# Flow attention ahead of two local-attention layers: eight scans joined into one, ScalarE's order, and the order of the first loads

**Profiler page.** The page is one execution under the profiler, slowest core; times in us unless marked ns, Lnnn a source line. Parts: engine busy times, 40 slices in busy tenths (PEclk is TensorE's granted clock), DMA queues, the critical chain, the costliest instruction groups (busy, mean ns, idle before and its releaser), DMA issues.

```text
span 1862.1 us, 36732 instructions
## 1 busy us (share of the span) xinstructions
PE 1744.9 (94%) x13690; PEld 1484.1 (80%) x13690; DVE 1391.7 (75%) x3800; ACT 955.2 (51%) x2120; POOL 494.3 (27%) x511
## 2 busy tenths in 40 slices
PE   4899999995799999999999998999999999999997
PEld 3788888874688888888888887888888888888875
DVE  3799898975677777777777777777777777777772
ACT  1344444431455655566556664555566556655562
POOL 1122222222222222222332231223222332333221
PEclk8799899987789999999999999999999999999998
DMA  6100000002010000000000011100000000000000
GB/s 192 33 13 13 13 13 13 13 12 66 4 36 6 4 4 5 5 4 4 4 4 6 4 50 47 43 23 15 22 16 15 15 16 22 16 15 15 22 16 24
DMA packets 46193, 40.16 MB, mean 22 GB/s; under 512 B 11260, under 2 KB 44048, under 8 KB 46016
## 3 DMA queue, kind: packets, MB, share of 16 engines
q1 hardware_dynamic: 44928, 36.76, 6.4%
q10 hardware_dynamic: 1088, 1.05, 0.2%
HBM read 25.22 MB, written 8.39 MB: 18 GB/s over the span
## 4 chain that ended last, share of the span: by engine, by line
PE 60%; DVE 8%; issue 5%; ACT 1%; POOL 1%; DMA 0%; POOLq 0%; DVEq 0%; SPq 0%
PE psum L1103 12%; PE psum L1181 12%; PE psum L1191 9%; PE psum L1129 7%; PE psum L1157 6%; PE psum L1164 6%; PE psum L1136 3%; PE psum L1119 2%; PE psum L1143 2%; DVE t L1488 1%; DVE t L1489 1%; DVE kT L1517 1%; DVE r_wide L1552 1%; DVE hid L1595 1%; ACT gate L1398 1%
## 5 line engine op out<-in xcount | busy, mean ns | idle before, releaser
L1370 ACT ACTIVATE probs<-probs,nmax,rn 128x256 f32<-128x256 f32 x512 | 300.4, 589 | 136.6 <-DVE nmax L1537 136.6
L1710 POOL TENSOR_TENSOR rn<-ss,mhalf 128x8 f32<-128x8 f32 x64 | 162.5, 2539 | 711.9 <-DVE ss L1502 711.9
L1103 PE MATMUL psum<-wqkv,hT 128*128 128x512 f32 x1152 | 304.1, 409 | 4.8 <-DVE hT L1468 4.8
L1181 PE MATMUL psum<-h2T,w 128*128 128x256 f32 (+1 forms) x2112 | 284.8, 289 | 1.4 <-DVE h2T L1589 1.4
L1181 PEld LDWEIGHTS psum<-h2T,w 128*128 128x128 f32 (+1 forms) x2112 | 260.9, 188 | 8.6 <-issue 5.3
L1103 PEld LDWEIGHTS psum<-wqkv,hT 128*128 128x128 f32 x1152 | 210.6, 192 | 57.3 <-issue 10.6
L1529 DVE CUSTOM_DVE_ANT_0 probs<-psum,mask 128x256 f32<-128x256 f32 x512 | 195.8, 420 | 44.3 <-PE psum L1129 44.2
L1595 DVE SCALAR_TENSOR_TENSOR hid<-psum,b,gate 128x256 f32<-128x256 f32 x192 | 92.5, 482 | 167.6 <-ACT gate L1398 167.6
L1191 PE MATMUL psum<-w,hid 128*128 128x256 f32 (+1 forms) x768 | 193.6, 397 | 1.2 <-DVE hid L1595 1.2
L1398 ACT ACTIVATE gate<-psum,b 128x256 f32<-128x256 f32 x192 | 91.1, 475 | 197.8 <-PE psum L1181 188.3
L1191 PEld LDWEIGHTS psum<-w,hid 128*128 128x128 f32 (+1 forms) x768 | 136.0, 190 | 57.0 <-issue 42.1
(11 more groups left out here) (149 smaller groups left out, 3154.4 us busy)
## 6 DMA issues: line engine op xcount, KB each, us to landing
raw<-in_wqkv SPq DMA_DIRECT2D x3, 1536.0 KB, 7.2
x<-in_x SPq DMA_DIRECT2D x32, 128.0 KB, 2.1
tab<-in_tables SPq DMA_DIRECT2D x2, 2048.0 KB, 10.8
x_scratch<-f_x SPq DMA_DIRECT2D x16, 256.0 KB, 2.1
x1t<-x_scratch SPq DMA_DIRECT2D x16, 256.0 KB, 4.0
out<-x SPq DMA_DIRECT2D x16, 256.0 KB, 3.7
hs<-x SPq DMA_DIRECT2D x64, 63.5 KB
raw<-in_w SPq DMA_DIRECT2D x4, 640.0 KB, 5.5
```

What stands on the lines that cost most here:

```text
L1103: mm = nc.tensor.matmul(psum[:, bank, :], hT[:, b, a, c, 1 - c:1 - c + P], wqkv[:, m, c, j * INNER:(j + 1) * INNER], start=(n == 0), stop= ...
L1181: mm = nc.tensor.matmul(psum[0:n, UP_BANK[r], g * 256:(g + 1) * 256], w1[:, m, c, f0:f0 + n], h2T[:, a, c, :], start=(k == 0), stop=(k == 5))
L1370: a = nc.scalar.activation(one, one, ACT.Exp, bias=nmax[:, h:h + 1], scale=rn[:, b, h:h + 1], accum_out=psm[:, h:h + 1])
L1710: nc.gpsimd.tensor_tensor(rn[:, b, HEADS:2 * HEADS], ss[:, b, HEADS:2 * HEADS], mhalf[:, 0:HEADS], ALU.pow).then_inc(rnorm_k, 1)
```

**Starting point.**

- median of 3 runs (range): 1871.57 us (1869.86 to 1872.58)
- profiled execution, span in it: 1864.04 us, 1862.1 us
- mean granted clock of the span: 0.953 of full speed
- busy: TensorE, VectorE, ScalarE, GpSimd: 94%, 75%, 51%, 27%
- end of the chain of work: PE 60%, DVE 8%, issue 5%, ACT 1%

**Reference program.**

```python
q, k = sigmoid(x @ Wq + bq), sigmoid(x @ Wk + bk);  v = x @ Wv + bv          # by head
sink_incoming   = normal / einsum('bhld,bhld->bhl', q + EPS, cumsum(k) + EPS)  # normal = 1..L
source_outgoing = normal / einsum('bhld,bhld->bhl', k + EPS, cumsum(q) + EPS)
conserved_sink   = einsum(q + EPS, cumsum(k * source_outgoing) + EPS) / normal
conserved_source = einsum(k + EPS, cumsum(q * sink_incoming) + EPS) / normal
sink_allocation = sigmoid(conserved_sink)
cs = exp(conserved_source);  source_competition = cs / cumsum(cs) * normal
out = causal_dot_product(q * sink_incoming / normal, k, v * source_competition) * sink_allocation
return out @ Wo + bo
# then two layers: local attention over windows of 128, and a gated FFN
```

**Modification.** The scratch tiles of q and k, the weighted q and k and the sums get one more column ahead of each row of 128. It holds the sum so far. One scan then runs over all 8 x 129 numbers of a partition: a tile of gates is 1 everywhere and 0 in the extra column, so each row restarts from its own carry (sum = gate x sum + source). The carries are copied to column 0 of the next source tile. Operands that leave out column 0 become strided.

On ScalarE the scaled copy of q and the copy of q and k stand before the sigmoid of the allocation rather than behind it. At the start the constants wait on three semaphores (identity; six early ones; wo and bo late), the input tiles are loaded ahead of the layers' weights and tables, and the flow weights are cast and subtracted in three pieces, V first.

```diff
-            def scans(t, i, src, name):
-                dve.wait_ge(S["reset"], 6)
-                for g in range(2 * DC):
-                    for b in range(B):
-                        a = nc.vector.tensor_tensor_scan(cum[:, g, b, :], ones, src[:, g, b, :], carry[:, i, g, b:b + 1], ALU.mult, ALU.add)
-                a.then_inc(S[name], 1)
+            def scans(t, i, src, after, name):
+                dve.wait_ge(S["reset"], NRESET)
+                whole = lambda a: a.rearrange("p g b n -> p (g b n)")
+                nc.vector.tensor_tensor_scan(whole(cum[:]), whole(gate[:]), whole(src), zero[:, 0:1], ALU.mult, ALU.add).then_inc(S[name], 1)
                 dve.wait_ge(S[name], t + 1)
-                nc.vector.tensor_copy(carry[:, i], cum[:, :, :, P - 1]).then_inc(S["carry1" if i == 0 else "carry2"], 1)
+                nc.vector.tensor_copy(after[:, :, :, 0], cum[:, :, :, P]).then_inc(S["carry1" if i == 0 else "carry2"], 1)
...
-                    scans(v, 1, wtd, "cum2")
+                    scans(v, 1, wtd[:], wtd, "cum2")
...
-                    scans(t, 0, qk[:, t % 2], "cum1")
+                    scans(t, 0, qk[:, t % 2], qk[:, (t + 1) % 2], "cum1")
...
                 if middle:
+                    act.wait_ge(S["qk_sig"], v + 1)
+                    if back:
+                        act.wait_ge(S["st_ps"], 2 * u + 2)
+                    nc.scalar.activation(q_odd[:].rearrange("p c b n -> p (c b) n"), qk[:, v % 2, 0:DC].rearrange("p c b n -> p (c b) n")[:, :, 1:],
+                                         ACT.Copy, scale=odd).then_inc(S["q_odd_done"], 1)
+                    if back:
+                        act.wait_ge(S["o_ps"], 2 * u + 2)
+                    nc.scalar.copy(qk_back[:].rearrange("p g b n -> p (g b) n"), qk[:, v % 2].rearrange("p g b n -> p (g b) n")[:, :, 1:]).then_inc(S["qk_copied"], 1)
                     act.wait_ge(S["cons_done"], v + 1)
                     if back:
                         act.wait_ge(S["fac_done"], v)
                     nc.scalar.activation(alloc[:], cons[:, 0], ACT.Sigmoid).then_inc(S["alloc_done"], 1)
 
 
-                    act.wait_ge(S["qk_sig"], v + 1)
-                    if back:
-                        act.wait_ge(S["st_ps"], 2 * u + 2)
-                    nc.scalar.activation(q_odd[:].rearrange("p c b n -> p (c b n)"), qk[:, v % 2, 0:DC].rearrange("p c b n -> p (c b n)"),
-                                         ACT.Copy, scale=odd).then_inc(S["q_odd_done"], 1)
-                    if back:
-                        act.wait_ge(S["o_ps"], 2 * u + 2)
-                    nc.scalar.copy(qk_back[:].rearrange("p g b n -> p (g b n)"), qk[:, v % 2].rearrange("p g b n -> p (g b n)")).then_inc(S["qk_copied"], 1)
...
-            act.wait_ge(S["in_raw"], 48)
-            nc.scalar.copy(wqkv[:, 0].rearrange("p c n -> p (c n)"), raw[:].rearrange("p c n -> p (c n)")).then_inc(S["w_high"], 1)
-            act.wait_ge(S["in_const"], NCONST)
+            def w_high(j):
+                act.wait_ge(in_raw[j], 16)
+                nc.scalar.copy(wqkv[:, 0, :, j * D:(j + 1) * D], raw[:, :, j * D:(j + 1) * D]).then_inc(S["w_high"], 1)
...
+            w_high(2)
+            w_high(0)
             apply_in(0)
+            w_high(1)
+            plain(act)
...
-            pe.wait_ge(S["in_const"], NCONST)
-            pe.wait_ge(S["w_ready"], 1)
+            pe.wait_ge(S["in_ident"], 16)
...
-            pool.wait_ge(S["in_const"], NCONST)
```

More of the change, by code:

```diff
@@ L197, in flow_block @@
         hT = sb("hT", [P, 2, DC, NP], F32R)
-        qk = sb("qk", [P, 2, 2 * DC, B, P])
+        qk = sb("qk", [P, 2, 2 * DC, B, P + 1])
         qk_back = sb("qk_back", [P, 2 * DC, B, P])
         q_odd = sb("q_odd", [P, DC, B, P])
-        cum = sb("cum", [P, 2 * DC, B, P])
-        carry = sb("carry", [P, 2, 2 * DC, B])
-        wtd = sb("wtd", [P, 2 * DC, B, P])
+        cum = sb("cum", [P, 2 * DC, B, P + 1])
+        gate = sb("gate", [P, 2 * DC, B, P + 1])
+        wtd = sb("wtd", [P, 2 * DC, B, P + 1])
         prod = sb("prod", [P, 2, 2 * DC, B, P])
@@ L227, in flow_block @@
         x1 = sb("x1", [P, B, D])
-        names = """in_const in_raw w_high w_ready reset stats_in mv_in ve_in rstd_in mr_in off_in hn_in hT_ps hT_high
+        names = """in_ident in_late ones_set in_const w_high w_ready reset stats_in mv_in ve_in rstd_in mr_in off_in hn_in hT_ps hT_high
             hT_low qk_ps v_ps qk_sig v_kept cum1 carry1 prod1 sums1 recip1 recip_n1 rT_ps rT_kept
@@ L235, in flow_block @@
         S = {n: sem(n) for n in names}
+        in_raw = [sem(f"in_raw{j}") for j in range(3)]
         in_x = [sem(f"in_x{b}") for b in range(B)]
@@ L249, in flow_block @@
         block = ctx.enter_context(nc.Block())
-        NCONST = 16 * 9
+        NCONST = 16 * 6
+        NRESET = 8
         def plain(eng):
@@ L262, in _ @@
             n = S["in_const"]
-            sp.dma_start(ident[:], w["ident"]).then_inc(n, 16)
+            sp.dma_start(ident[:], w["ident"]).then_inc(S["in_ident"], 16)
+            n = S["in_const"]
             for j, m in enumerate(("bq", "bk")):
@@ L266, in _, with load_x @@
             sp.dma_start(bv[:], w["bv"].rearrange("(a d) -> a d", a=1).partition_broadcast(P)).then_inc(n, 16)
-            sp.dma_start(bo[:], w["bo"].rearrange("(a d) -> a d", a=1).partition_broadcast(P)).then_inc(n, 16)
             sp.dma_start(consts[:], w["flow_masks"]).then_inc(n, 16)
+            sp.dma_start(count[:], w["counts"]).then_inc(n, 16)
             sp.dma_start(spread[:], w["head_spread"]).then_inc(n, 16)
-            sp.dma_start(count[:], w["counts"]).then_inc(n, 16)
+            def load_x(t):
+                for b in range(B):
+                    sp.wait_ge(in_x[b], 16 * t)
+                    sp.dma_start(x[:, b, t, :], x_dram[b, bass.ds(t * P, P)]).then_inc(in_x[b], 16)
+            load_x(1)
+            sp.dma_start(bo[:], w["bo"].rearrange("(a d) -> a d", a=1).partition_broadcast(P)).then_inc(S["in_late"], 16)
+            for t in range(2, nt):
+                load_x(t)
             shared.load_wqkv(sp, 0)
             shared.load_tab(sp, 0)
-            for t in range(1, nt):
-                for b in range(B):
-                    plain(sp)
-                    sp.wait_ge(in_x[b], 16 * t)
-                    sp.dma_start(x[:, b, t, :], x_dram[b, bass.ds(t * P, P)]).then_inc(in_x[b], 16)
             shared.load_mask(sp)
             for t in range(nt):
-                plain(sp)
                 sp.wait_ge(S["x1_done"], t + 1)
@@ L432, in step @@
                     pe.wait_ge(S["hT_low"], t + 1)
+                    if t == 0:
+                        pe.wait_ge(S["w_ready"], 1)
                     v_stage(t)
@@ L458, in step @@
                         pe.wait_ge(S["weighted"], v + 1)
+                    if t == 0:
+                        pe.wait_ge(S["w_ready"], 3)
                     qk_stage(0)
@@ L478, in step @@
                         pe.wait_ge(S["v_kept"], t + 1)
+                    if u == 0:
+                        pe.wait_ge(S["in_late"], 32)
                     wo_stage(u)
                 if front:
+                    if t == 0:
+                        plain(pe)
                     head_sums(t, 0, 4, "prod1", "sums1")
@@ L487, in _ @@
         def _(act):
-            for j, m in enumerate(("Wq", "Wk", "Wv")):
-                act.dma_start(raw[:, :, j * D:(j + 1) * D], w[m].rearrange("(c p) n -> p c n", p=P)).then_inc(S["in_raw"], 16)
-            act.dma_start(wo[:], w["Wo"].rearrange("(c p) n -> p c n", p=P)).then_inc(S["in_const"], 16)
-            act.wait_ge(S["in_raw"], 48)
-            nc.scalar.copy(wqkv[:, 0].rearrange("p c n -> p (c n)"), raw[:].rearrange("p c n -> p (c n)")).then_inc(S["w_high"], 1)
-            act.wait_ge(S["in_const"], NCONST)
+            order = (2, 0, 1)
+            for j in order:
+                m = ("Wq", "Wk", "Wv")[j]
+                act.dma_start(raw[:, :, j * D:(j + 1) * D], w[m].rearrange("(c p) n -> p c n", p=P)).then_inc(in_raw[j], 16)
+            act.dma_start(wo[:], w["Wo"].rearrange("(c p) n -> p c n", p=P)).then_inc(S["in_late"], 16)
+            def w_high(j):
+                act.wait_ge(in_raw[j], 16)
+                nc.scalar.copy(wqkv[:, 0, :, j * D:(j + 1) * D], raw[:, :, j * D:(j + 1) * D]).then_inc(S["w_high"], 1)
             def apply_in(t):
@@ L539, in step @@
                     for g in range(2 * DC):
-                        a = nc.scalar.activation(qk[:, t % 2, g].rearrange("p b n -> p (b n)"), psum[:, 4 + g // 2, (g % 2) * NP:(g % 2 + 1) * NP],
+                        a = nc.scalar.activation(qk[:, t % 2, g, :, 1:], psum[:, 4 + g // 2, (g % 2) * NP:(g % 2 + 1) * NP].rearrange("p (b n) -> p b n", b=B),
                                                  ACT.Sigmoid, bias=bqk[:, g // DC, g % DC:g % DC + 1], scale=1.0)
@@ L582, in norm_rest @@
             def norm_rest(tag, i, t):
-                plain(dve)
                 dve.wait_ge(S["stats_" + tag], t + 1)
@@ L614, in scans @@
```

(29 more changed lines are left out.)

**Forecast.** It took VectorE's chain to be on the path in the flow stage, TensorE's work close behind. Waits 16, half-empty steps 3, start 8 and clock 2 sum to 29 us less: 1842 us, range 1826 to 1858.

**Outcome.** The kernel now needs 2.3% less time.

The changed kernel takes 1829.78 us (median; 1826.83 to 1832.64) against 1872.07 us for the kernel before on the same chip: ratio 0.9773, 95% interval 0.9758 to 0.9788, or 42.3 us less. The profiled execution took 1828.05 us with a span of 1826.2 us, 35.9 us under the span before.

What follows compares the result with a forecast made beforehand.

Steps and rivals of the forecast that it cites:

- VectorE is on the path, and TensorE close behind: Flow stage, first fifth of the span: VectorE's chain is on the path; TensorE waits only some 1.2 us a step.
- A step's VectorE chain shortens by about 1.8 us: Flow steps, two scan passes each: one long scan replaces eight, shortening VectorE's chain by 0 to 3.8 us, taken as 1.8.
- TensorE gives back only its waits: Full flow steps: TensorE can return only its waiting, 1.0 to 1.3 us in each of 14, about 16 us.
- The start gives 8 us: Kernel start: awaiting the input tile alone, the first projection begins near 12 us instead of 20.37, 8 us earlier.
- The half-empty steps at both ends give 3 us: The few flow steps at both ends, where nothing hides a scan: perhaps 3 us more.
- The clock gives 2 us: Flow stage, granted clock about 0.9: fewer waits may return a little, 2 us in the sum.
- The way in which it might have ended slower: Strided operands make VectorE's passes or long scan dearer by 1 us a step: about 1878 us; chance of slower 0.03.

**Why the prediction was right, and where it was short.**

The forecast was 29 us less, and 42.3 us came. The time, 1829.78 us, lies inside the stated range of 1826 to 1858 us only because that range reached 16 us below the forecast: the mechanism was right, and two terms of the sum above all, the steps and the clock, were too small.

The main cause of the 42.3 us is that VectorE's chain got shorter: one scan over 1,032 numbers takes 2.38 us where eight scans of 128 took 3.12 us, twice a step, and TensorE's wait for the products (ahead of the matmuls that sum them by head), 6.2 us over 280 us before, is 0.0 after. With the long scans alone the kernel took 1850.66 us against 1869.98, 19.3 us less. The new start alone gave 6.9 us and ScalarE's order alone 2.2 us, which is not clear of the noise. The 14 us that are missing to 42.3 came only with the parts together. In the profiled executions the spans of the three parts alone fall short of the whole change by 26.4 us, and steps that ran below full clock account for 26.2 us of that.

- **VectorE is on the path, and TensorE close behind: right.** With the long scans alone a step at full granted clock fell from 22.98 to 22.03 us, with ScalarE's order alone to 22.50 us, with both to 21.57 us. VectorE's busy time fell by 1.4 us a step, and the step by 1.49 us in the whole change.
- **A step's VectorE chain shortens by about 1.8 us: right in kind, a little high.** Two passes fell by 0.74 us each, 1.5 us a step, to 2.38 us a pass. That is 2.31 ns a number, 1.9 times the 1.20 ns of the elementwise pass over 1,024 numbers (1224 ns). The Trainium skill's page "DVE: opcode table, instruction layouts, handler registers and perf-mode slots" (Datapath and trigger behaviour) says the built-in scan runs at half throughput; the trace agrees. The eight short scans cost 390 ns each, of which 128 x 2.31 = 296 ns is this rate; the join takes away nearly all of the other 94 ns, eight times.
- **TensorE gives back only its waits, 1.0 to 1.3 us a step, 16 us in all: mis-sized.** A step at full clock gave 1.49 us, 19.4 us over the 13 full steps. TensorE's idle time fell by 1.07 us a step (22.98 - 21.50 before, 21.50 - 21.09 after), about as forecast, partly by luck: 0.30 us of the forecast's waits was idle time of a weight load, with the matmul behind it not waiting, and 0.37 us of waiting for the low part of the input was not in the sum, because the waits were read from a step whose clock had fallen (0.93), in which that wait does not show. But TensorE's busy time fell by 0.41 us too, with the same 247 matmuls. Of that 0.26 us lies at the wait for the products, as the output projection (f_oT) and the head sums behind it show, before and then after:

```profile
103.64 1.97 PE L393 MATMUL f_psum<-f_wo,f_oT 128*128 128x256 f32 x8
106.18 1.95 PE L325 MATMUL f_psum<-f_consts,f_prod 128*128 128x8 f32 x16 [0.57 <-DVE f_prod L621]
```

```profile
92.32 1.97 PE L396 MATMUL f_psum<-f_wo,f_oT 128*128 128x256 f32 x8
94.13 1.85 PE L328 MATMUL f_psum<-f_consts,f_prod 128*128 128x8 f32 x16
```

From the start of the projection to the end of the head sums it was 4.49 us with a wait of 0.57 us, and 3.66 us with none: 0.83 us less. Without the wait the head sums begin 0.16 us before the projection's last matmul ends, and they take 0.10 us less. So a busy TensorE in the profile still held time that VectorE's chain cost.

- **ScalarE's order: in the forecast without a term of its own.** It is worth 0.48 us of a full-clock step, since the copies stood ahead of the cast that the low part of the input and the first projection need. Alone its gain was not clear by time (ratio 0.999, interval 0.9962 to 1.0017).
- **The start gives 8 us: right.** The first projection began at 12.40 us instead of 20.37, and the forecast was 12. With the start alone the kernel took 1863.06 us against 1869.98, so that 7 us of it arrived.
- **The half-empty steps at both ends give 3 us: near.** From the first projection to the first pass over the weighted numbers 0.7 us went, in the steps next to it and next to the end 0.3 and 1.0 us, and from the last pass to the layers 2.7 us, 4.7 us in all. The clock was low in parts of these, so it is not shown that the scans alone gave it.
- **The clock gives 2 us: too small.** From 60 to 340 us the mean granted clock rose from 0.93 to 0.98 of full speed (2.4 GHz), and 4 of 14 steps fell below full, against 10. In the profiled spans that is 6.2 us of the full steps: what they took beyond 13 steps at full clock fell from 11.8 to 5.6 us. The medians fell by 6.4 us more than the spans (42.3 against 35.9), because the clock also differs between executions of one kernel: the kernel before lay between 1863.05 and 1876.64 us in 19 runs, at mean clocks from 0.953 to 0.945, and its profiled execution (1864.04 us) was one of the quicker ones. No profile shows where those 6.4 us went; that they are the clock's is an inference from these pairs of time and clock.

Why the clock stays up is not settled. With spare matmuls put into TensorE's waits, the kernel before took 1863.64 us against 1871.17 and its runs' mean clocks rose a little, from 0.949 to 0.953, which speaks for the waits. But in its profile every full step had a clock of 0.93, though TensorE idled only 0.3 us of it, less than the changed kernel's 0.4; it fell to 1.2 GHz for some 3 us behind the head sums, transposes and scores, where TensorE had hardly waited. With ScalarE's order alone idle time fell from 1.48 to 1.10 us of a step at full clock, and the mean clock over 280 us was lower than before, 0.89; with the long scans alone it was 0.93, as before. So idle time alone does not explain it. The kernels with long scans had 4 to 6 low steps of 14, those with eight scans and no spare matmuls 8 to 10, in one profiled execution each. That is a pattern at most, not a shown cause.

The way in which it might have ended slower, strided operands that make VectorE's passes dearer, did not come: the pass over the weighted numbers took 1224 ns against 1225, the products 683 ns in both. On ScalarE the strided copies took 1046 ns against 1029 and 728 against 706, and TensorE's wait for the cast behind them was gone all the same.

**What to carry to other kernels.**

Where an engine runs a row of short scans with separate carries, a gate of zero in an extra column joins them into one; what that gives is the fixed time of the others, here 0.74 us of 3.12, and it counts as far as the chain lies on the path. When two engines alternate, the fall in idle time of the busier one need not be all that a shorter chain on the other gives: here it was 1.07 us of 1.49, and the rest came out of busy time, which had held some of the waiting. Parts whose gain is under a per cent are read from the spacing of steps at equal granted clock, since executions of one kernel differed by 14 us here, along with their mean clock, and gains of parts measured alone need not add up to the gain of the whole, here 28.4 of 42.3 us.

**What the runs showed of the hardware that was not expected.**

One of GpSimd's small operations now lasts until VectorE's scan ends. It works on 128x2 numbers (f_off) and takes 0.20 us before; after, from the timeline of GpSimd and of VectorE:

```profile
82.52 0.20 POOL L791 TENSOR_TENSOR f_mr<-f_mv,f_rstd 128x2 f32<-128x2 f32 x1
82.79 2.07 POOL L793 TENSOR_TENSOR f_off<-f_zero,f_mr 128x2 f32<-128x2 f32 x1
```

```profile
82.48 2.38 DVE L626 TENSOR_TENSOR_SCAN f_cum<-f_gate,f_zero,f_wtd 128x1032 f32<-128x1032 f32 x1
```

It ends at 84.86 us, with the scan. From 60 to 340 us its mean is 946 ns, against 194 ns before: beside a long scan it takes up to 2.07 us, elsewhere 0.20. Beside the eight short scans it had kept its 0.19 us. The wait cost nothing here, since ScalarE needs the result only at 88.06 us. The Trainium skill's page "SBUF — State Buffer" (SBUF: two separate sides) says that VectorE and GpSimd hold their shared ports for a whole instruction, a VectorE operation with two SBUF inputs among them, while the other blocks; the trace agrees with 2.07 us, the scan and f_off both reading SBUF. It agrees less well for the operation before it (f_mr), which begins 0.04 us behind the scan's start and keeps its 0.20 us. GpSimd's times are rough in the profile, and no run here varied this by itself.
